# Dummy products of a matrix of ones on TensorE, a two-piece load of the constants, and a reordered start of a four-stage attention and expert kernel

## The diff under test

TensorE no longer waits for the loads before its first instruction but for a memset of the matrix `ones`, now GpSimd's first of this program; the wait for the loads moves into `first_turns`. A `warm(4)` is now two products of `ones` with `ones` instead of four transposes of the identity, and it needs no load. Seven calls of `warm` stand around `first_turns`, and others are added, moved or given another wait. The identity is loaded by itself, and the rest of the constants after the first tile's rows and context; `rotate_a(0)` waits for that second piece. The written-out steps on TensorE, ScalarE, GpSimd and VectorE are put in a new order: two rounds of turns before the first `rows_a`, for instance, and the key products before the first scores. The loop from step 5 on is the same text.

```diff
@@ -228,7 +228,7 @@
         out_rows_c_at, out_c_at = M1[:, 0:P], B0[:, 0:P]
         rows_d_at, product_d_at = B0[:, 0:P], M1[:, 0:P]
 
-        names = """first_loaded keys_loaded rest_loaded first_tr first_ready tr_done tr_copied sim_done sim_ready rhs_tr rhs_done
...
@@ -280,9 +280,10 @@
                 sp.wait_ge(S["d_out_ready"], t + 1)
                 sp.dma_start(out[t, :, :], d_out[:, t % NOUT, :]).then_inc(stored[t % NOUT], 16)
 
-            sp.dma_start(const[:, :], table).then_inc(S["first_loaded"], 16)
+            sp.dma_start(const[:, 0:C_COS], table[:, 0:C_COS]).then_inc(S["first_loaded"], 16)
             at(0, load_x)
             at(0, load_ctx)
+            sp.dma_start(const[:, C_COS:C_ALL], table[:, C_COS:C_ALL]).then_inc(S["table_loaded"], 16)
             at(1, load_x)
             at(1, load_ctx)
             for to, of in rest:
@@ -296,11 +297,12 @@
 
         @block.tensor
         def _(pe):
-            pe.wait_ge(S["setup_pool"], 4)
-            pe.wait_ge(S["first_loaded"], FIRST_LOADED)
+            pe.wait_ge(S["ones_ready"], 1)
 
 
             def first_turns():
+                pe.wait_ge(S["setup_pool"], 4)
+                pe.wait_ge(S["first_loaded"], FIRST_LOADED)
                 for j in range(4):
                     last = pe.transpose(M0[:, j * P:(j + 1) * P], raw[:, WQ0 + j, :], ident)
                 last.then_inc(S["first_tr"], 1)
@@ -344,8 +346,8 @@
             def warm(n, by):
 
                 freed(pe, by)
-                for _ in range(n):
-                    pe.transpose(H[:, 512:512 + P], ident, ident)
+                for _ in range(n // 2):
+                    pe.matmul(H[:, 512:512 + P], ones[:, :], ones[:, :], start=True, stop=True)
 
             def rows_a(t, by=None):
                 pe.wait_ge(S["a_xn_ready"], t + 1)
@@ -575,92 +577,106 @@
                       ("c_v_ready", 1, 1, t + 3), ("d_out_ready", 1, 1, t - 1))
                 pe.matmul(product_d_at, d_yqt[:, t % 2, :], rhs_q[:, :], start=True, stop=True).then_inc(S["d_int"], 1)
 
+            warm(4, by=())
+            warm(4, by=())
             first_turns()
+            warm(4, by=())
+            warm(4, by=())
+            warm(4, by=())
+            warm(4, by=())
+            warm(4, by=())
+            turn(0)
+            turn(1)
             rows_a(0, by=())
-            project_a(0, by=("first_ready", 1))
-            turn(0)
-            values_a(0, by=())
-            warm(4, by=())
-            turn(1)
-            scores(0, by=((), ("a_rope_ready", 1), ()))
-            warm(4, by=("tr_copied", 2))
             turn(2)
             turn(3)
+            values_a(0, by=())
+            turn(4)
+            warm(4, by=("tr_copied", 4))
+            warm(4, by=("tr_copied", 4))
+            project_a(0, by=("first_ready", 1))
+            key_weights()
+            scores(0, by=((), ("a_rope_ready", 1), ()))
+            turn(5)
+            turn(6)
             weights(0, 0, by=("a_vready", 1))
             weights(0, 1, by=("xct_ready", 1))
+            warm(4, by=("tr_copied", 6))
+            warm(4, by=("tr_copied", 6))
+            weights(0, 2, by=("a_exp", 3))
             weigh(0, 0, by=("a_ptcopy", 1))
-            turn(4)
-            warm(4, by=("tr_copied", 4))
-            weights(0, 2, by=("a_exp", 3))
             weigh(0, 1)
-            key_weights()
             weights(0, 3, by=("a_ptcopy", 2))
             weigh(0, 2)
-            turn(5)
             weigh(0, 3)
-            turn(6)
+            warm(4, by=("tr_copied", 6))
             heads_back_a(0, by=("a_ptcopy", 4))
+            warm(4, by=("tr_copied", 6))
             turn(7)
             output_rows_a(0, by=("a_ht_ready", 1))
+            output_a(0, by=("a_exp", 4))
+            turn_rhs()
+            keys_c(0, by=("a_o_ready", 1))
             warm(4, by=("tr_copied", 8))
-            output_a(0, by=("a_exp", 4))
-            warm(4, by=("tr_copied", 8))
-            keys_c(0, by=("a_o_ready", 1))
-            turn_rhs()
...
@@ -889,8 +905,8 @@
             take_heads_a(0)
             take_output_a(0)
             spread_keys_c(0)
+            normalise_b(0)
             normalise_a(1)
-            normalise_b(0)
             take_rows_b(0)
             take_rows_a(1)
             take_similarities(0)
...
@@ -956,11 +972,11 @@
 
         @block.gpsimd
         def _(pool):
+            pool.memset(ones[:, :], 1.0).then_inc(S["ones_ready"], 1)
             pool.memset(neghalf[:, :], -0.5)
             pool.memset(epsilon[:, :], EPS)
             pool.memset(neground[:, :], -ROUND)
             pool.memset(posround[:, :], ROUND)
-            pool.memset(ones[:, :], 1.0)
             pool.memset(a_v[:, :, :, VW:P // GROUP], 0.0)
             pool.memset(a_v[:, :, :, DK:VW], 1.0)
             pool.memset(c_va[:, :, :, DK:VW], 1.0)
...
@@ -1172,6 +1188,8 @@
 
             def rotate_a(t):
                 dve.wait_ge(S["a_proj"], t + 1)
+                if t == 0:
+                    dve.wait_ge(S["table_loaded"], 16)
                 wait(dve, S["a_qk_ready"], t - 1)
                 dve.tensor_tensor(a_rope[:, t % 2, :], proj_a_at, rope_t, ALU.mult).then_inc(S["a_rope_ready"], 1)
 
@@ -1384,53 +1402,53 @@
             variances(-1)
             shifts(-1)
             first_copies()
-            rotate_a(0)
-            stats_a(1)
             turned(0)
             turned(1)
+            turned(2)
+            turned(3)
+            stats_a(1)
+            turned(4)
+            rotate_a(0)
+            scaled_keys()
             largest(0, 0)
             largest(0, 1)
+            turned(5)
+            columns()
+            mean_a(1)
             largest(0, 2)
-            turned(2)
+            stats_a(2)
             largest(0, 3)
-            turned(3)
-            stats_a(2)
-            mean_a(1)
-            turned(4)
-            columns()
-            scaled_keys()
-            turned(5)
-            turned(6)
             sums_a(0)
             heads_a(0)
+            turned(6)
             turned(7)
             add_x1(0)
             stats_b(0)
             mean_b(0)
             variances(0)
             shifts(0)
+            mean_a(2)
             quantised_rhs()
             rotate_a(1)
+            pair_sums_here(0, 5)
...
```

More of the change, by code:

```diff
@@ L229, in build @@
         rows_d_at, product_d_at = B0[:, 0:P], M1[:, 0:P]
-        names = """first_loaded keys_loaded rest_loaded first_tr first_ready tr_done tr_copied sim_done sim_ready rhs_tr rhs_done
+        names = """ones_ready table_loaded first_loaded keys_loaded rest_loaded first_tr first_ready tr_done tr_copied sim_done sim_ready rhs_tr rhs_done
         columns_ready bo_done bias_ready rq_ready rq_done rhs_ready setup_pool
@@ L613, in _ @@
             rows_b(0, by=("a_ptcopy", 3))
+            warm(4, by=("tr_copied", 8))
             project_a(1, by=("b_xst_ready", 1))
-            output_bias()
+            warm(4, by=("tr_copied", 8))
             similarities(0, by=("x1_ready", 1))
             values_a(1, by=("a_ot_ready", 1))
-            turn_rhs_back()
-            warm(4, by=("bias_ready", 1))
-            warm(4, by=("bias_ready", 1))
+            warm(4, by=("tr_copied", 8))
+            warm(4, by=("tr_copied", 8))
             scores(1, by=(("a_exp", 2), ("a_rope_ready", 2), ("b_here_ready", 1)))
[L622 to L625, removed]
+            warm(4, by=("tr_copied", 8))
+            warm(4, by=("tr_copied", 8))
+            output_bias()
             weights(1, 0, by=("a_vready", 2))
@@ L631, in _ @@
             weigh(1, 1)
+            warm(4, by=("bias_ready", 1))
             weights(1, 3, by=("a_ptcopy", 6))
+            weigh(1, 2)
+            turn_rhs_back()
+            weigh(1, 3)
             warm(4, by=("bias_ready", 1))
-            weigh(1, 2)
-            weigh(1, 3)
+            warm(4, by=("bias_ready", 1))
             heads_back_a(1, by=("a_ptcopy", 8))
             warm(4, by=("bias_ready", 1))
+            output_rows_a(1, by=("a_ht_ready", 2))
+            keys_c(1, by=("a_o_ready", 2))
+            output_a(1, by=("a_exp", 8))
+            warm(4, by=("bias_ready", 1))
+            warm(4, by=("bias_ready", 1))
+            hidden(0, 0)
+            rows_b(1, by=("a_ptcopy", 7))
             hidden(0, 1)
-            keys_c(1, by=("a_o_ready", 2))
-            output_rows_a(1, by=("a_ht_ready", 2))
-            output_a(1, by=("a_exp", 8))
+            similarities(1, by=("x1_ready", 2))
+            rows_a(2, by=("c_kbd_ready", 2))
+            project_a(2, by=("b_xst_ready", 2))
+            warm(4, by=("b_gelu", 2))
             warm(4, by=("b_gelu", 2))
@@ L644, in _ @@
             warm(4, by=("b_gelu", 2))
-            warm(4, by=("b_gelu", 2))
-            rows_a(2, by=("c_kbd_ready", 2))
             experts(0, 0, (1,))
-            project_a(2, by=("a_ptcopy", 7))
+            scores(2, by=(("a_exp", 6), ("a_rope_ready", 3), ("b_here_ready", 2)))
             experts(0, 1)
```

(89 more changed lines are left out.)

## The computation

```python
x = x + _L0_xattn_ref(_layernorm(x), ctx, ctx, W_q, W_k, W_v, W_o)     # stage a: 16 heads, rotary positions
x = x + _L0_ffn_ref(_layernorm(x), norm_w, wq, keys, expert_down, expert_up)   # stage b: product-key experts
x = x + _L1_xattn_ref(_layernorm(x), ctx, Wq, bq, Wk, bk, Wv, bv, Wo, bo)      # stage c: strided attention
x = x + _L1_ffn_ref(_layernorm(x), rhs)                                # stage d: product in 8-bit integers

# stage b, per row: 8 heads, the 16 best of 32 x 32 pairs of keys
q = (x_norm @ wq).reshape(B, T, HEADS, 2, DIM_KEY)
sim = jnp.einsum('bthpd,hkpd->pbthk', q, keys)
...
hidden = gelu(jnp.einsum('btd,bthkd->bthk', x_norm, expert_down[final_idx])) * relu(final_scores)
out = jnp.einsum('bthk,bthkd->btd', hidden, expert_up[final_idx])
```

## Where the time went without the edit

| | before |
|---|---|
| median of 3 runs | 980.75 us (979.97 to 981.57) |
| the profiled execution's own time | 983.12 us |
| span of the profiled execution | 981.3 us |
| VectorE (DVE) busy | 906.9 us (92%) |
| TensorE matmul (PE) busy | 903.9 us (92%) |
| GpSimd (POOL) busy | 737.8 us (75%) |
| ScalarE (ACT) busy | 723.7 us (74%) |

### Profiler output for the unedited kernel

The page is one execution under the profiler, slowest core; times in us unless marked ns, Lnnn a source line. Parts: engine busy times, 40 slices in busy tenths (PEclk is TensorE's granted clock), DMA queues, the critical chain, the costliest instruction groups (busy, mean ns, idle before and its releaser), DMA issues.

```text
span 981.3 us, 24334 instructions
## 1 busy us (share of the span) xinstructions
PE 903.9 (92%) x7408; PEld 717.5 (73%) x7408; DVE 906.9 (92%) x3523; ACT 723.7 (74%) x2274; POOL 737.8 (75%) x471
## 2 busy tenths in 40 slices
PE   5878899999999999999999999999999999999886
PEld 4656777777777777777777777777777777777774
DVE  3598999999999999999999999999999999999982
ACT  3466777778787777887877778788777787877543
POOL 1277778877878887788888877878788778888930
PEclk9899999999999999999999999999999999999875
DMA  5000000000000000000000000000000000000000
GB/s 156 7 6 6 7 2 6 7 7 9 10 10 6 6 9 9 10 9 10 10 2 9 10 9 10 9 10 8 4 9 10 9 10 10 4 5 4 4 4 12
DMA packets 20400, 11.21 MB, mean 11 GB/s; under 512 B 3888, under 2 KB 20016, under 8 KB 20144
## 3 DMA queue, kind: packets, MB, share of 16 engines
q1 hardware_dynamic: 19024, 8.08, 3.1%
q10 hardware_dynamic: 1248, 1.57, 0.5%
HBM read 7.54 MB, written 2.10 MB: 10 GB/s over the span
## 4 chain that ended last, share of the span: by engine, by line
PE 42%; DVE 35%; issue 10%; ACT 10%; POOL 2%; DMA 1%; DVEq 0%; SPq 0%; POOLq 0%; ACTq 0%
PE H L463 11%; DVE b_w L1286 7%; DVE b_crest L1244 5%; DVE b_ctop L1250 4%; PE PT L412 4%; PE SC L520 4%; ACT L729 3%; DVE b_cg L1293 3%; PE M L444 3%; PE SC L387 3%; PE B L401 3%; DVE a_nmax L1181 3%; DVE b_ctop L1237 2%; POOL b_sum L998 2%; PE M L401 2%
## 5 line engine op out<-in xcount | busy, mean ns | idle before, releaser
L998 POOL TENSOR_TENSOR b_sum<-b_sim 128x1024 f32<-128x1024 f32 x224 | 551.2, 2482 | 96.8 <-DVE b_w L1286 96.6
L1286 DVE SCALAR_TENSOR_TENSOR b_w<-b_sum,b_thr 128x1024 f32<-128x1024 f32 x224 | 307.6, 1376 | 1.1
L463 PE MATMUL H<-const,b_w 128*128 128x128 f32 x2048 | 283.8, 281 | 8.2 <-DVE b_w L1286 7.5
L463 PEld LDWEIGHTS H<-const,b_w 128*128 128x128 f32 x2048 | 230.0, 143 | 71.2 <-DVE b_w L1286 36.8
L847 ACT ACTIVATE c_p<-SC,c_nmax 128x128 f32<-128x128 f32 (+3 forms) x512 | 109.9, 335 | 25.2 <-DVE c_nmax L1316 25.2
L760 ACT ACTIVATE a_p<-SC,a_nmax 128x128 f32<-128x128 f32 x256 | 69.8, 384 | 63.8 <-DVE a_nmax L1181 63.7
L982 POOL TENSOR_TENSOR rstd<-variance,neghalf 128x4 f32<-128x4 f32 (+3 forms) x37 | 34.4, 930 | 81.9 <-DVE variance L1162 81.7
L729 ACT ACT_TABLE_LOAD x64 | 82.1, 1283 | 1.1
L1026 POOL TENSOR_TENSOR b_cand<-b_rest,b_top 128x256 f32<-128x256 f32 x32 | 50.3, 1572 | 37.8 <-DVE b_rest L1223 37.8
L760 ACT ACTIVATE a_p<-M,a_nmax 128x128 f32<-128x128 f32 x256 | 74.4, 393 | 0.9 <-DVE a_nmax L1181 0.9
L722 ACT ACTIVATE a_pt<-B 128x512 f32<-128x512 f32 x64 | 39.0, 610 | 47.5 <-PE B L401 47.5
(11 more groups left out here) (170 smaller groups left out, 2070.3 us busy)
## 6 DMA issues: line engine op xcount, KB each, us to landing
a_x<-in_x_dram SPq DMA_DIRECT2D x32, 64.0 KB, 1.9
out_dram<-d_out SPq DMA_DIRECT2D x32, 64.0 KB, 1.8
a_ctx<-in_ctx_dram SPq DMA_DIRECT2D x64, 8.0 KB, 1.6
raw<-in_L_ffn_wq_dram ACTq DMA_DIRECT2D x1, 1024.0 KB, 6.3
a_ctx<-in_ctx_dram SPq DMA_DIRECT2D x32, 32.0 KB, 1.9
a_ctx<-in_ctx_dram SPq DMA_DIRECT2D x32, 16.0 KB, 1.6
raw<-n_L_ffn_expert_down_dram SPq DMA_DIRECT2D x1, 512.0 KB, 4.8
up_sb<-in_L_ffn_expert_up_dram SPq DMA_DIRECT2D x1, 512.0 KB, 5.0
```

Of the source, the lines that this page charges most:

```text
L463: last = pe.matmul(H[:, c * P:(c + 1) * P], b_w[:, h % NW, c * P:(c + 1) * P], ident, start=(h == 0 and c % 4 == 0), stop=(h == EH - 1), i ...
L998: pool.tensor_tensor(b_sum[:, (len(THERE) * t + k) % NS, :].rearrange("p (i j) -> p i j", j=NKEY), b_sim[:, t % 2, 2 * h, :].unsqueeze(2). ...
L1286: dve.scalar_tensor_tensor(b_w[:, h % NW, :], of, b_thr[:, t % 2, h:h + 1], of, ALU.is_ge, ALU.mult)\
```

## On the chip

Run time stayed within half a per cent, up by 0.33%.

| | before | changed (14 runs each) |
|---|---|---|
| median, lowest to highest | 980.82 us (978.02 to 983.80) | 984.10 us (981.69 to 986.28) |
| ratio to the kernel before | | 1.0033, 95% interval 1.0021 to 1.0046 |
| profiled execution: own time, span | 983.12 us, 981.3 us | 985.15 us, 983.3 us |
| VectorE busy | 906.9 us | 906.4 us |
| TensorE matmul busy | 903.9 us | 910.0 us |

What follows compares the result with a forecast made beforehand. The prediction took VectorE to set the loop and TensorE at its lower clock level to bound most of the first 35 us. Its terms, 4 + 2 + 1 - 2 + 1 = 6 us, gave 974.8 us, between 968 and 979.5.

Steps and rivals of the forecast that it cites:

- VectorE's code is untouched, so what counts is how much sooner the first tiles reach it.: VectorE, 92% busy, sets the loop from 35 us on; the change acts only before that; no size of its own.
- closing gaps: Steps 1 to 4: the new order closes some VectorE gaps, a gain of 1 us.
- The clock term: TensorE, 22.79 to 32.73 us: dummies hold the upper clock level, halving 9.94 us at best; 4 us counted.
- The start term: Before 14.04 us: TensorE at full pace earlier, 2 us of at best 2.3; context lands perhaps 1 us earlier.
- What the new order gives back in the start: Tile 0: two rounds of turns, waiting for key loads, precede its rows, key products its scores; 2 us lost.
- The strongest other way: Start: clock falls again despite dummies, tile 0 waits about 3 us more; about 984 us; chance of slower 0.08.

Runs made afterwards that it cites:

- the start alone: The kernel before, steps in old order, with only the products of ones as dummies and the constants in two pieces: 980.71 us, ratio 0.9994 (0.9976 to 1.0011).

## Looking back

### Why the prediction was wrong

The forecast was 974.8 us, 6 us faster; the kernel took 984.1, 3.3 us slower. x1 of a tile is VectorE's sum that ends stage a of it, and its time tells how far a kernel has come.

**The main cause.** One moved VectorE call made the kernel slower. The first expert weights of tile 1 now stand ahead of tile 0's x2. GpSimd's next pair sum (an addition that fills 128x1024 elements) had waited for those weights; freed, it starts at 85.92 us, 0.07 us ahead of VectorE's shift (three elements a partition, which tile 2's layer norm needs), and the shift takes 1.86 us instead of 0.16, ending within 0.02 us of the pair sum. Behind the shift TensorE idles 2.67 us instead of 1.01, its granted clock falls to half (1.2 GHz) for about 6.8 us, and the similarities (TensorE's product that VectorE's next search reads) take 2.07 us instead of 1.13. The kernel before with that call alone moved (and the threshold that it reads) took 1.0039 of its time (1.0022 to 1.0056), as much as the whole change with 1.0033 (1.0021 to 1.0046). The changed kernel with the call put back took 1.0012 (0.9995 to 1.0028): not to be told from the kernel before, nor, as the intervals overlap, by its time alone from the changed one. In the traces the call costs 2.5 us between x1 of tile 2 and of tile 3 (32.64 against 30.13 us): 1.6 us for the wait and 0.9 us for the clock, which stayed up when TensorE's gap was filled with ten more products of ones (31.70 us).

On this the Trainium skill's page "SBUF — State Buffer", section "SBUF: two separate sides", says that VectorE and GpSimd share one pair of ports as an exclusive lock: whichever starts first holds it for its whole instruction, a VectorE operation with two operands in SBUF against a GpSimd operation that reads SBUF included. The trace agrees: the shift reads its mean and its root from SBUF, the pair sum reads the similarities there, and 1.86 us is what was left of the pair sum.

**"VectorE's code is untouched, so what counts is how much sooner the first tiles reach it."** That holds for the loop, where both kernels take 28.2 us a tile. The step that failed is the next one: the moved VectorE and GpSimd calls ahead of the loop were booked as closing gaps, a gain of 1 us, without asking whom each moved call releases. From x1 of tile 0 to x1 of tile 3 the kernel before takes 78.97 us, the changed kernel 82.06, and 79.54 with the call put back: a loss of 3.1 us where a gain of 1 was counted. Two places lose. One is the call above. The other lies between x1 of tile 1 and of tile 2, which took 27.31 us in the changed kernel and 27.30 with the call put back, against 25.62 and 25.74 in two traces of the kernel before. VectorE is as busy there as before (24.4 us against 24.2), so nearly all of the 1.6 us is waiting, and its longest wait is 1.47 us for the similarities of tile 1, whose top search now stands ahead of tile 2's rotation. That this order is the cause was not tried. Part of it came back between tiles 2 and 3: with the call put back the step took 30.13 us, 0.8 less than the 30.91 of the kernel before.

**The clock term (4 us counted).** The prediction took TensorE's 9.94 us from 22.79 to 32.73 us as half pace throughout. The granted clock stood at half only from 26.0 to 32.8 us, 6.8 us, and the slices of the profile say the same: 0.80 of one stretch of 10 us and 0.86 of the next make 4.0 and 2.8 us at half. Most of the key products ran at full pace. And the fall is that execution's, not one of every execution: a second trace of the unchanged kernel has none, with x1 of tile 0 at 32.30 us instead of 34.42, so there were 2.1 us to win at tile 0, not 4 to 5. The first execution's own time was 983.12 us, above all three of the times that gave the median of 980.75, and this stood in the table of the profile; the second took 979.13 us. Nor did the dummies hold the upper level: of four traces with the new start two fell to half, at 19.6 and 19.9 us, for about 3.4 us each. Of 58 executions of the kernel before, the 26 with a mean granted clock of 0.982 or more took 978.0 to 981.7 us, the 25 with 0.979 or less 980.9 to 985.1. That mean counts falls near the end as well, so it does not say how many had the early one.

**The start term (2 us for the earlier full pace, 1 us for the context).** The mechanism was right and the size too large. With only the new dummies and the two-piece load, in the old order, x1 of tile 0 came at 30.93 us against 32.30 in the second trace of the kernel before, both without the early fall: 1.4 us, not 3. It stays 1.4 us at tile 3 (109.83 against 111.27), yet the time of that kernel, 0.9994 (0.9976 to 1.0011), can't be told from the kernel before. Of the lead 1.2 us are left at tile 31 (900.91 against 902.11), and none at the end: both spans are 977.3 us. It goes in the last 75 us, in which the clock falls differently in the two traces.

**What the new order gives back in the start (2 us counted).** Right in kind, too large. The scores of tile 0 start at 19.51 us instead of 15.68, behind the turns and the key products, and with the call put back x1 of tile 0 comes at 31.48 us, 0.55 later than with the start alone: 0.55 us, not 2.

**The sum as measured.** Between two traces without an early fall, the change without the moved call brings x1 of tile 0 0.82 us sooner than the kernel before (31.48 against 32.30) and x1 of tile 3 0.25 us sooner (111.02 against 111.27): it is worth close to nothing. The moved call then costs 2.5 us. In its own trace the changed kernel has x1 of tile 3 at 114.83 us, 3.56 us later than the kernel before: 2.5 us from the call and 1.3 that stand already at tile 0 (32.77 against 31.48), where the clock fell in that execution, less the 0.25. So 2.5 of the 3.3 us of the medians have a cause that was tried; no run assigns the rest.

**The strongest other way** named the right time, 984 us, for another reason: tile 0 waiting behind the turns while the clock falls again. Both happened in the profiled execution, and tile 0 was still 1.65 us ahead of the first trace. That the time agrees is luck.

**What stays open.** How often the clock falls early in each kernel isn't settled by one to four traces of each start; in the old order it put x1 of tile 0 0.9 and 2.1 us later. The falls near the end, behind 910 us, differ from trace to trace too; no run told them apart.

### What to carry to other kernels

Before a median is explained from a trace, compare the profiled execution's own time with that median: a stall that the faster executions do not have can't be saved from them. When a call on an in-order engine is moved, list what its semaphore releases on the other engines and what then runs beside the next short operation on the critical path; here one early 1.3 us call let a 1.9 us pair sum start just ahead of a 0.16 us shift.

### What the runs showed of the hardware that was not expected

- A VectorE operation of three elements a partition took 1.86 or 1.87 us in each of the four traces in which a GpSimd pair sum had started 0.06 to 0.07 us ahead of it, and 0.16 us in the four others.
- At the TensorE gap of 2.67 to 2.87 us ahead of tile 2's rows the granted clock fell, in it or within 0.5 us behind it, in three traces of three; with the gap filled or of about 1 us it stayed at 1.00 there in five of five. The Trainium skill's page "TensorE: Matmul & The Clock Gate", section "What's actually happening", calls the lower level the default, from which activity releases the engine, and these eight traces agree at this place.
- The early fall fits less well: in the first trace of the kernel before the clock went to 0.50 at about 26 us, behind TensorE work without a break since 20 us, and in the changed kernel at 19.6 us, right behind the key products; other executions of the same instructions had no fall there.
- The granted clock reads 1.00 in the first 16 us of the kernel before, though four transposes took 0.85 us there at 14.04 us and 0.44 us at 21.56: in the start, pace is read from the durations.
